# The order of a preparation stage: four small loads on ScalarE's queue, and the first weights split ahead of the second chunk of x

## The chip, the cores and the metric

The kernel runs on the eight cores of one Trainium2 chip. The metric is the device time in microseconds of the slowest core, the median of several runs. In every core TensorE multiplies, VectorE and ScalarE work on tiles and empty the accumulators (PSUM), GpSimd (POOL in the profile) does elementwise work in SBUF, and SyncE (SP) issues DMAs and does nothing else here. ScalarE can issue DMAs too, from its own queue. The engines run their own instructions in order and wait for one another by semaphores.

## What is computed

One transformer layer: a layer norm, and on its result attention with a relative bias beside a feed-forward net with binarised weights; both are added to x. Here x is 4 x 2048 x 256, with 16 heads of 16 channels and 1024 hidden channels.

```
xn = layernorm(x)                               # over 256 channels
q, k, v = xn @ Wq + bq, xn @ Wk + bk, xn @ Wv + bv
energy = q k^T + bias_table[clip(i - j + N - 1)]
att = softmax(energy / (sqrt(256) * clip(temperature, 0.1, 10)))
attn = (att @ v) @ Wp + bp
h = gelu(xn @ binarize(w1)^T + b1)
ffn = h @ binarize(w2)^T + b2
out = x + attn + ffn
```

## The kernel before

Two cores share a batch: each has half of its tokens (1024) as queries and all 2048 as keys. The tokens are cut into four chunks of 512, taken in CHUNK_ORDER (0, 2, 1, 3); in the functions below, i counts chunks in that order. The kernel has a preparation, and then a steady part, in which a written plan (STEPS) interleaves maxima, scores, exponentials, products with v and the feed-forward net. Only the preparation, some 40 us long, is touched by the change.

Precision comes from splitting: a float32 matrix is held as a high and a low float16 part, and a product is three matmuls over two halves of the channels, six in all. To split the weights they are first scaled by a power of two that depends on the largest weight, bias and table entry. So the preparation is this:

- moments_of(i) on VectorE waits for chunk i of x and takes its statistics; root(i) on ScalarE takes the square root; weigh(i) on VectorE makes the scale and shift; normalise(i) on ScalarE applies them; turn_x(i) on TensorE transposes the chunk (eight transposes); take_high(i) on ScalarE and take_low(i) on VectorE empty PSUM into the two parts.
- largest() on VectorE waits until seven loads are there (w_loaded: three weights, temperature, bias table, bq, bk) and finds the largest values, writing them into w_diag with two tensor_scalar instructions (L860, L862); spread_bound() on TensorE brings the result to all partitions; inverse() on VectorE makes the factor from it.
- w_part on ScalarE and split_w on VectorE make the high and low part of one weight matrix. factors() on VectorE makes the factors of the biases and of q.
- early_qk(i) on TensorE is one projection of EARLY = k0, q0, k2, k1, k3, q1 (letter and chunk). It needs the split weights and take_low of its chunk. take_early(i) on ScalarE adds the bias, part_of(i) on VectorE and low_early(i) on GpSimd make its two parts, and load_first(i) on SyncE copies these into the stacks that the maxima read. The first maximum waits for the copies of k0, q0 and k2.
- scale_bias and split_bias on GpSimd scale the table for the bias, after factors(). GpSimd begins with memsets, the last two of them on k_stack (L1071).
- Behind the sixth projection the plan starts: split_w("v") on VectorE, and eight value projections on TensorE (L484) with maxima (L506) between them.

Each engine goes through these calls in a fixed order, written by hand, and the calls of SyncE stand in the order of its DMAs. x_turned, xn_ok and the like are counting semaphores, so that each engine waits only for what a call needs, but also for every call ahead of it on its own engine.

Of the kernel before, what the change touches and what calls it, by code (L numbers as in the profile page):

```python
# [19 lines left out]
P = 128  # L20
# [155 lines left out]
def build(nc, x, wq, bq, wk, bk, wv, bv, wp, bp, tab, temperature, w1t, b1, w2t, b2, out):  # L176
    with ExitStack() as ctx:
# [138 lines left out]
        def row_on_all(v):  # L316
            return bass.AP(tensor=v.tensor, offset=v.offset, ap=[[0, P], [1, v.shape[0]]])
# [8 lines left out]
        def _(sp):  # L326
# [9 lines left out]
            def load_first(i):  # L336
# [4 lines left out]
                for half in range(2) if what == "q" else (c // QCHUNKS,):  # L341
# [5 lines left out]
            sp.dma_start(w_qkv[:, 1], weight(wk)).then_inc(w_loaded, 16)  # L347
            sp.dma_start(w_qkv[:, 0], weight(wq)).then_inc(w_loaded, 16)
            sp.dma_start(w_qkv[:, 2], weight(wv)).then_inc(w_loaded, 16)
            sp.dma_start(scale[:, :], row_on_all(temperature)).then_inc(w_loaded, 16)  # L350
            sp.dma_start(tab_in, tab).then_inc(w_loaded, 16)
            sp.dma_start(bqk_col[:, 0, :], bq.rearrange("(k p) -> p k", p=P),
                         allow_slow_non_contiguous=True).then_inc(w_loaded, 16)
            sp.dma_start(bqk_col[:, 1, :], bk.rearrange("(k p) -> p k", p=P),
                         allow_slow_non_contiguous=True).then_inc(w_loaded, 16)
            for c in CHUNK_ORDER[1:]:
                load_x(c)
            sp.dma_start(bv_row[:, :], row_on_all(bv)).then_inc(rows_loaded, 16)
# [80 lines left out]
        def _(pe):  # L439
            def turn_x(i):  # L440

                pe.wait_ge(xn_ok, i + 1)
                at_least(pe, xt_low_ok, KT * (i - 1))
                for k in range(KT):
                    for t in range(TPC):
                        last = pe.transpose(ps[:, 2 * (i % 2) + k, t * P:(t + 1) * P],  # L446
                                            xn[:, i % 2, t, k * P:(k + 1) * P], ident[:, :])
                    last.then_inc(x_turned, 1)
# [17 lines left out]
            def early_qk(i):  # L466
                what, c = EARLY[i]
                pe.wait_ge(w_split, SPLIT_ORDER.index(what) + 1)
                pe.wait_ge(xt_low_ok, KT * (CHUNK_ORDER.index(c) + 1))
                at_least(pe, prep_taken, i - 3)  # L470
                project_qk(4 + i % 4, what, c, 0).then_inc(prep_ready, 1)
# [154 lines left out]
            pe.wait_ge(ident_ok, IDENTS)  # L626
            turn_x(0)
            spread_bound()
            turn_x(1)
            early_qk(0)  # L630
            early_qk(1)
            early_qk(2)
            turn_x(2)
            turn_x(3)
# [31 lines left out]
        def _(act):  # L666
            def root(i):
                act.wait_ge(var_ok, i + 1)
                act.activation(std[:, i, :], moments[:, i, :, 1], ACT.Sqrt,
                               bias=eps_col[:, 0:1]).then_inc(std_ok, 1)  # L670

            def normalise(i):

                act.wait_ge(rstd_ok, i + 1)
                at_least(act, x_turned, KT * (i - 1))
                for t in range(TPC):
                    last = act.activation(xn[:, i % 2, t, :], x_in[:, TPC * CHUNK_ORDER[i] + t, :], ACT.Identity,  # L677
                                          scale=rstd[:, i, t:t + 1], bias=shift[:, i, t:t + 1])
                last.then_inc(xn_ok, 1)

            def w_part(what):
                act.wait_ge(inverse_ok, 1)
                which = "qkv".index(what)
                act.activation(w_high[:, which], w_qkv[:, which], ACT.Copy,
                               scale=w_inverse[:, 0:1]).then_inc(w_high_ok, 1)

            def take_high(i):
                for k in range(KT):
                    act.wait_ge(x_turned, KT * i + k + 1)
                    act.activation(xt_high[:, CHUNK_ORDER[i], k, :], ps[:, 2 * (i % 2) + k, :], ACT.Copy,  # L690
                                   scale=X_SCALE).then_inc(xt_high_ok, 1)
# [11 lines left out]
            def take_early(i):  # L703
                act.wait_ge(factors_ok, 1)
                act.wait_ge(prep_ready, i + 1)
                take_qk(i, EARLY[i][0], 0, 4 + i % 4).then_inc(prep_taken, 1)
# [48 lines left out]
            def gelus(place, f, ms):  # L755
# [5 lines left out]
                                          bias=b1_col[:, m:m + 1], scale=gelu_scale[:, m:m + 1])  # L761
                last.then_inc(ring_taken, 1)

            root(0)
            normalise(0)
            root(1)
            normalise(1)
            take_high(0)
            root(2)
            w_part("k")  # L770
            w_part("q")
            take_high(1)
            normalise(2)
            take_early(0)
            root(3)
            take_early(1)
            normalise(3)
            take_high(2)
            take_early(2)
# [22 lines left out]
        def _(dve):  # L802
# [190 lines left out]
            weigh(0)  # L993
            largest()
            moments_of(1)
            weigh(1)
            moments_of(2)
            inverse()
            take_low(0)
            factors()  # L1000
            split_w("k")
            split_w("q")
            weigh(2)
            take_low(1)
            moments_of(3)
            part_of(0)
            weigh(3)
            part_of(1)
            take_low(2)
# [27 lines left out]
        def _(pool):  # L1037
# [63 lines left out]
            def low_early(i):  # L1101
                what, c = EARLY[i]
                pool.wait_ge(high_ok, i + 1)
                low_part(i, what, c, 0)
# [67 lines left out]
            ones_beside_v()  # L1172
            ones_of_stacks()
            low_early(0)
            scale_bias()
            low_early(1)
            low_early(2)
            low_early(3)
            split_bias()
# [60 lines left out]
```

## Time and profile before

| what | us |
|---|---|
| median of 3 runs | 474.81 (473.87 to 475.31) |
| profiled span of the slowest core, core 4 | 472.9 |
| profiled spans of cores 0 to 7 | 468.9, 472.3, 472.1, 472.1, 472.9, 472.4, 470.3, 471.2 |
| TensorE busy over the span | 434.2 (92%) |
| VectorE busy | 380.7 (80%) |
| ScalarE busy | 352.6 (75%) |
| GpSimd busy | 202.0 (43%) |

The span runs from the first to the last instruction of a core, in one profiled execution; that execution has no time apart from its spans. The runs are measured on their own. In the first 38 us TensorE is busy for under half of the time, while in nearly all of the steady part it is at 90% or more. In the profile L12 is line 12 of the kernel, and a time such as 24.06 is counted from the start of the span.

### The profile page before, as it was taken

The page shows a single profiled execution, that of the slowest core. Times are in us where ns is not written, and L with a number is a line of the kernel's source. Part 1 is how long each engine was busy: PE and PEld are TensorE (multiplying, and loading weights), DVE is VectorE, ACT ScalarE, POOL GpSimd, SP SyncE. Part 2 cuts the span into 40 slices and gives each one's busy share as a digit, 9 for nine tenths or more (in the row PEclk, how much of TensorE's full clock was granted, in tenths as well). Part 3 has the DMA queues.
Part 4 walks back from the last instruction along what each step waited for, and adds up shares of the span by engine and source line. Part 5 has one row for each costly group of instructions (what it writes and reads, how often), then busy time and mean ns, then how long its engine had stood idle before and what let it go on. Part 6 is the DMA issues. An engine that isn't in the chain of part 4 may idle for free.

```text
span 472.9 us, 8367 instructions; the slowest of 8 cores (468.9 to 472.9 us)
## 1 busy us (share of the span) xinstructions
PE 434.2 (92%) x2924; PEld 138.6 (29%) x2924; DVE 380.7 (80%) x818; ACT 352.6 (75%) x377; POOL 202.0 (43%) x288
## 2 busy tenths in 40 slices
PE   0387998999999999999999999999999999999996
PEld 0233642222223222253223222222222222223534
DVE  1976868999996987958996978999999999999123
ACT  3466667878788889846788889878878787878480
POOL 8148166222222594846222684852222222223252
PEclk9998998999999999999999999999999999999999
DMA  6913423231314122140313131232231413100002
GB/s 174 271 36 86 73 44 71 78 79 34 90 23 91 24 68 45 35 78 2 91 31 83 23 89 25 36 78 44 70 72 41 90 26 90 23 2 1 2 1 89
DMA packets 26777, 28.51 MB, mean 60 GB/s; under 512 B 5376, under 2 KB 19456, under 8 KB 26736
## 3 DMA queue, kind: packets, MB, share of 16 engines
q1 hardware_dynamic: 26736, 27.99, 26.7%
q8 instruction: 23, 0.38, 0.3%
q14 instruction: 18, 0.15, 0.1%
HBM read 20.36 MB, written 1.20 MB: 46 GB/s over the span
## 4 chain that ended last, share of the span: by engine, by line
PE 53%; DVE 38%; issue 4%; ACT 3%; DMA 2%; SPq 1%; ACTq 0%
DVE peaks L925 32%; PE ps L550 14%; PE ps L506 13%; PE ps L527 6%; PE ps L462 4%; PE ps L534 3%; PE ps L484 3%; PE ps L600 2%; DMA bqk_col<-in_bk 2%; PE ps L620 2%; PE ps L589 2%; PE ps L601 1%; PE ps L590 1%; ACT exps L724 1%; PE ps L560 1%
## 5 line engine op out<-in xcount | busy, mean ns | idle before, releaser
L724 ACT ACTIVATE exps<-ps,exp_scale 128x1024 f32<-128x1024 f32 x256 | 272.4, 1112 | 69.8 <-PE ps L527 47.9
L925 DVE TENSOR_REDUCE peaks<-ps 128x1 f32<-128x512 f32 x448 | 281.9, 680 | 23.1 <-PE ps L506 21.9
L506 PE MATMUL ps<-k_stack,q_stack 48*128 48x512 f16 x512 | 164.9, 386 | 6.6 <-DVE peaks L925 3.2
L527 PE MATMUL ps<-q_stack,k_stack 50*128 50x512 f16 x512 | 147.7, 382 | 2.0 <-ACT q_part L695 0.7
L550 PE MATMUL ps<-exps,v_ones 128*32 128x512 f32 x1024 | 136.4, 605 | 0.0
L1143 POOL TENSOR_SCALAR peak_rest<-peak 128x4 f32<-128x4 f32 x32 | 7.1, 222 | 205.0 <-DVE peak L930 205.0
L506 PEld LDWEIGHTS ps<-k_stack,q_stack 48*128 48x128 f16 x512 | 41.3, 93 | 170.9 <-DVE peaks L925 137.6
L922 DVE CUSTOM_DVE_ANT_0 ps<-ps,bias_max 128x512 f32<-128x512 f32 x64 | 43.5, 702 | 19.5 <-PE ps L506 19.5
L1117 POOL TENSOR_TENSOR early<-early 128x512 f16<-128x512 f32 x32 | 37.1, 1159 | 2.5
L1048 POOL TENSOR_TENSOR early<-early,zero_col 128x512 f16<-128x512 f32 x32 | 33.3, 1039 | 11.4 <-DVE x_in L949 7.7
L527 PEld LDWEIGHTS ps<-q_stack,k_stack 50*128 50x128 f16 x512 | 30.5, 94 | 17.3 <-ACT exps L724 6.3
L550 PEld LDWEIGHTS ps<-exps,v_ones 128*32 128x32 f32 x1024 | 20.1, 108 | 29.8 <-issue 29.8
L731 ACT ACTIVATE early<-ps 128x512 f32<-128x512 f32 x32 | 19.2, 600 | 3.5 <-PE ps L550 3.5
L534 PE MATMUL ps<-bias_exp,flip 128*128 128x128 f16 (+1 forms) x128 | 21.7, 251 | 0.0
L446 PE MATMUL ps<-ident,early 128*128 128x128 f32 x32 | 6.0, 351 | 14.8 <-ACT early L677 14.8
L1153 POOL TENSOR_TENSOR hid_parts<-early,hid_parts 128x512 f16<-128x512 f32 x16 | 18.5, 1155 | 1.3
L1098 POOL TENSOR_TENSOR k_part<-qk_val,k_part 128x512 f16<-128x512 f32 x8 | 9.7, 1217 | 19.2 <-DVE k_part L841 17.4
L1048 POOL TENSOR_TENSOR hid_parts<-early,zero_col 128x512 f16<-128x512 f32 x16 | 16.6, 1039 | 1.3
L1151 POOL TENSOR_TENSOR early<-early,hid_inverse 128x512 f32<-128x512 f32 x16 | 16.6, 1039 | 0.0
L560 PEld LDWEIGHTS ps<-fold,early 128*128 128x128 f16 x256 | 8.5, 96 | 26.1 <-DVE peaks L925 24.3
L600 PE MATMUL ps<-sign,hid_parts 128*128 128x256 bf16 x64 | 14.5, 273 | 0.7 <-issue 0.6
L601 PE MATMUL ps<-sign,hid_parts 128*128 128x256 bf16 x64 | 14.4, 273 | 0.0
(136 smaller groups left out, 389.1 us busy)
## 6 DMA issues: line engine op xcount, KB each, us to landing
bias_max<-bias_dram SPq DMA_DIRECT2D x16, 640.0 KB, 4.7
bias_exp<-bias_dram SPq DMA_DIRECT2D x16, 256.0 KB, 4.2
x_in<-in_x SPq DMA_DIRECT2D x4, 512.0 KB, 9.7
q_stack<-q_part SPq DMA_DIRECT2D x30, 64.0 KB, 2.3
k_stack<-k_part SPq DMA_DIRECT2D x30, 64.0 KB, 2.3
k_stack<-k_part SPq DMA_DIRECT2D x34, 32.0 KB, 2.0
q_stack<-q_part SPq DMA_DIRECT2D x34, 32.0 KB, 2.0
hid_parts<-in_w1t SPq DMA_DIRECT2D x1, 1024.0 KB, 7.0
```

The source lines that it names most:

```text
L506: pe.matmul(ps[:, max_slot(place), :], q_stack[rows, n % SLOTS, queries], k_stack[rows, n % SLOTS, pair * CHUNK:(pair + 1) * CHUNK], start ...
L527: last = pe.matmul(ps[:, bank + b, :], k_stack[rows, n % SLOTS, i * P:(i + 1) * P], q_stack[rows, n % SLOTS, c * CHUNK:(c + 1) * CHUNK], s ...
L534: last = pe.matmul(ps[:, bank + b, 0:width], flip16[:, :], bias_exp[:, n % 2, 2 * half + part, 2 * P - width:2 * P], start=False, stop=par ...
L550: last = pe.matmul(ps[g * VCOLS:(g + 1) * VCOLS, ATT_BANK, :], v_ones[:, key_tile, n, :], exps[:, tile % RING, :], start=quad == 0, stop=q ...
L600: pe.matmul(dst, hid_high[:, m, cols], sign2[:, m, :], start=m == 0, stop=False)
L601: last = pe.matmul(dst, hid_low[:, m, cols], sign2[:, m, :], start=False, stop=m == HT - 1)
L724: act.activation(exps[:, at:at + len(tiles), :], ps[:, bank:bank + len(tiles), :], ACT.Exp, scale=exp_scale[:, 0:1]).then_inc(ring_taken, 1)
L731: act.activation(att, ps[:, ATT_BANK, :], ACT.Copy).then_inc(att_copied, 1)
L922: dve.tensor_tensor_reduce(out=src, in0=src, in1=near, scale=1.0, scalar=-3.0e38, op0=ALU.add, op1=ALU.max, accum_out=into).then_inc(unit_ ...
L925: dve.tensor_reduce(into, src, AX.X, ALU.max).then_inc(unit_done, 1)
L1048: return pool.tensor_tensor(to, what, zero_col[:, 0:1].to_broadcast([P, what.shape[1]]), ALU.add)
L1117: pool.tensor_tensor(att_parts[:, 1, :], att, att_parts[:, 0, :], ALU.subtract).then_inc(att_split, 1)
```

## The change

Four things are reordered; no instruction is added or removed.

- The loads of temperature, table, bq and bk leave SyncE's queue and stand at the head of ScalarE's program, biases first.
- TensorE runs the first two projections ahead of turn_x(1) in place of behind it.
- VectorE runs inverse() right behind moments_of(1), and the splits of the k and q weights ahead of factors() and moments_of(2); part_of(0) goes ahead of moments_of(3).
- ScalarE takes take_high(0) ahead of root(1), the high parts of the weights ahead of normalise(1), and take_high(1) and take_early(0) ahead of normalise(2), take_early(1) ahead of root(3). GpSimd runs low_early(1) ahead of scale_bias().

```diff
             sp.dma_start(w_qkv[:, 2], weight(wv)).then_inc(w_loaded, 16)
-            sp.dma_start(scale[:, :], row_on_all(temperature)).then_inc(w_loaded, 16)
-            sp.dma_start(tab_in, tab).then_inc(w_loaded, 16)
-            sp.dma_start(bqk_col[:, 0, :], bq.rearrange("(k p) -> p k", p=P),
-                         allow_slow_non_contiguous=True).then_inc(w_loaded, 16)
-            sp.dma_start(bqk_col[:, 1, :], bk.rearrange("(k p) -> p k", p=P),
-                         allow_slow_non_contiguous=True).then_inc(w_loaded, 16)
             for c in CHUNK_ORDER[1:]:
                 load_x(c)
...
             turn_x(0)
             spread_bound()
-            turn_x(1)
             early_qk(0)
             early_qk(1)
+            turn_x(1)
             early_qk(2)
...
+            act.dma_start(bqk_col[:, 0, :], bq.rearrange("(k p) -> p k", p=P),
+                          allow_slow_non_contiguous=True).then_inc(w_loaded, 16)
+            act.dma_start(bqk_col[:, 1, :], bk.rearrange("(k p) -> p k", p=P),
+                          allow_slow_non_contiguous=True).then_inc(w_loaded, 16)
+            act.dma_start(scale[:, :], row_on_all(temperature)).then_inc(w_loaded, 16)
+            act.dma_start(tab_in, tab).then_inc(w_loaded, 16)
             root(0)
             normalise(0)
+            take_high(0)
             root(1)
-            normalise(1)
-            take_high(0)
-            root(2)
             w_part("k")
             w_part("q")
+            normalise(1)
+            root(2)
             take_high(1)
+            take_early(0)
             normalise(2)
-            take_early(0)
+            take_early(1)
             root(3)
-            take_early(1)
             normalise(3)
             take_high(2)
             take_early(2)
...
             largest()
             moments_of(1)
+            inverse()
             weigh(1)
-            moments_of(2)
-            inverse()
             take_low(0)
-            factors()
             split_w("k")
             split_w("q")
+            factors()
+            moments_of(2)
             weigh(2)
             take_low(1)
+            part_of(0)
             moments_of(3)
-            part_of(0)
             weigh(3)
...
             low_early(0)
+            low_early(1)
             scale_bias()
-            low_early(1)
             low_early(2)
```

## Rows read from the trace of the kernel before

**Rows 1.** Spans of the cores: core, us, mean granted clock of TensorE.

```profile
core 0: 468.9 us, clock 1.000
...
core 3: 472.1 us, clock 0.992
core 4: 472.9 us, clock 0.993
```

**Rows 2.** The chain of waits that ended last, core 4: start us, us, what.

```profile
4.24 7.73 DMA bqk_col<-in_bk
...
15.55 1.32 DVE stats L815 x4
...
17.64 0.19 DVE rstd L824
...
18.01 1.33 DVE stats L815 x4
...
19.74 0.32 DVE bound L867
...
22.06 0.06 DVE scale L880
...
23.34 0.67 DVE w_low L907
...
24.06 5.31 PE ps L462 x12
...
35.65 2.76 PE ps L462 x12
...
38.48 0.79 ACT qk_val L695
...
42.18 2.06 PE ps L484 x12
```

**Rows 3.** Timeline of ScalarE on core 3, at take_early(5).

```profile
37.37 0.78 ACT L695 ACTIVATE qk_val<-ps,bqk_col,q_factor 128x512 f32<-128x512 f32 x1 [0.61 <-PE ps L462]
```

**Rows 4.** Timeline of core 4, 0 to 15 us: start us, us, engine, line.

```profile
2.28 0.47 SPq L349 DMA_DIRECT2D early<-in_wv  x1
...
8.69 5.36 POOL L1071 MEMSET k_stack<- 32x3072 f16 x2
...
11.99 1.22 DVE L852 TENSOR_REDUCE ends<-early 128x1 f32<-128x1024 f32 x1 [3.50 <-DMA bqk_col<-in_bk]
...
14.87 0.29 DVE L860 TENSOR_SCALAR qk_val<-ident,ends 128x128 f32<-128x128 f32 x1
```

**Rows 5.** DMA issues of core 4: count, KB each, median us to landing.

```profile
early<-in_wv SPq DMA_DIRECT2D x1, 256.0 KB, 5.9
```

**Rows 6.** Timeline of VectorE on core 6, 8 to 15 us.

```profile
12.91 1.21 DVE L860 TENSOR_SCALAR qk_val<-ident,ends 128x128 f32<-128x128 f32 x1
...
14.37 0.74 DVE L815 BATCH_NORM_STATS2 stats<-x_in 128x6 f32<-128x256 f32 x2
```

**Rows 7.** Timeline of TensorE on core 4.

```profile
30.52 1.04 PE L446 MATMUL ps<-ident,early 128*128 128x128 f32 x8
...
43.18 0.42 PE L484 MATMUL ps<-w_low,xt_high 128*128 128x256 f16 x1
...
46.38 0.27 PE L484 MATMUL ps<-w_low,xt_high 128*128 128x256 f16 x1
```

**Rows 8.** Timeline of ScalarE on core 4, 29 to 35 us.

```profile
29.46 0.78 ACT L695 ACTIVATE qk_val<-ps,bqk_col,q_factor 128x512 f32<-128x512 f32 x1 [1.25 <-PE ps L462]
...
30.14 2.06 ACT L677 ACTIVATE early<-x_in,shift,rstd 128x256 f32<-128x256 f32 x4
...
32.10 1.06 ACT L690 ACTIVATE xt_high<-ps 128x512 f16<-128x512 f32 x2
...
33.06 0.68 ACT L695 ACTIVATE qk_val<-ps,bqk_col 128x512 f32<-128x512 f32 x1
...
33.63 1.08 ACT L690 ACTIVATE xt_high<-ps 128x512 f16<-128x512 f32 x2
```

## The prediction

> **What bounds the kernel now.** I first read the spans of the cores [rows 1], since the time is that of the slowest. Core 4 is the slowest with 472.9 us, core 3 has 472.1 and core 0 468.9, so a gain on core 4 alone is worth 0.8 us at most. The measured median, 474.81 us, lies 1.9 us over the profiled span of 472.9; no separate time of the profiled execution is given, so I sum in spans and add 1.9 at the end.
>
> Then the chain that ended last, up to the steady part [rows 2]. It starts with the load of bk (issued 4.24, landed 11.97), goes through VectorE to the first projection on TensorE at 24.06, through ScalarE's last early bias (38.48) and the split of the v weights to the v projections at 42.18. From there on the two kernels issue the same instructions in the same order, so what the change is worth is how far it moves the start of take_early(5), 38.48 on core 4 and 37.37 on core 3 [rows 2, 3]. Everything behind it follows: on core 3 it is 472.1 - 37.4 = 434.7 us, on core 4 472.9 - 38.5 = 434.4.
>
> **The small loads.** w_loaded wants seven loads; on SyncE the last, bk, lands at 11.97 and VectorE had then been idle for 3.50 us, since 8.49 [rows 2, 4]. Moved to ScalarE's queue the four are issued from about 0.7 us on, some 0.5 us apart. Had bk its old 7.73 us to landing, it would be there at 1.2 + 7.7 = 8.9. The v weights, issued at 2.28 and 5.9 us on the way [rows 4, 5], land at 8.2. So largest() could start at about 8.9, 3.1 us earlier on core 4.
>
> It can't use all of that. Its tensor_scalar into w_diag (L860) starts 2.88 us after its first reduction [rows 4]. On core 6, whose loads came earlier, it started at 12.91, took 1.21 us in place of 0.29 and ended at 14.12, just after GpSimd's two memsets of k_stack (8.69 + 5.36 = 14.05), and the next statistics started at 14.37 [rows 4, 6]. The Trainium skill (SBUF — State Buffer, "SBUF: two separate sides") has VectorE and GpSimd share a port pair that one instruction holds exclusively; the rows agree for this form, and by that rule 14.37 would stay the floor. I take 14.37 as the new start of the second chunk's statistics on every core: 1.1 us gained on core 4 (15.55 in the chain, some 0.1 after the true start), and nothing on core 3, which is 1.1 us ahead of core 4 at take_early(5) and so, by the same steps, has its statistics at 14.4 already. Bounds: without the floor the start would be 8.9 + 3.5 = 12.4 (another 2.0 us); with the small loads late by up to 2 us it is still 14.37, as the statistics follow largest()'s start by 3.5 us (15.55 - 11.99 on core 4), which leaves it until 10.9.
>
> The small loads now stand beside the first chunk of x and the weights. The Trainium skill (DMA: Bandwidth & Descriptors, "Issuing engines are not separate DMA queues") says that both queues run on the same 16 engines and interleave; that would bring x later, not the sum, for those 2 us cover it. ScalarE's issue time, four times 0.5 us, lies in time before the first root, whose result VectorE has used by 8.49, and is hidden; SyncE's later loads leave 1.9 us earlier, and nothing waits for them.
>
> **To the first projection.** From the statistics VectorE now runs: moments_of(1) 19.74 - 18.01 = 1.73 (18.01 is where weigh's 0.37 from 17.64 ends), inverse() and take_low(0) together 22.06 - 19.74 = 2.32, weigh(1) 0.37, the first split_w 24.06 - 23.34 = 0.72 [rows 2]. moments_of(2) (1.73) and factors() (23.34 - 22.06 = 1.28) are out of the way. The first matmul comes at 14.37 + 1.73 + 2.32 + 0.37 + 0.72 = 19.5, 4.6 us earlier than core 4's 24.06 and 3.5 earlier than on core 3. ScalarE's w_part("k") fits under take_low(0), as it did.
>
> **Where that gain goes.** turn_x(1) used to lie ahead of the two projections, in time in which TensorE had nothing to do. Now it stands behind them. The twelve matmuls take 5.31 us [rows 2], so they end at 24.8. Half of the turn's 1.04 us [rows 7] brings the first half of chunk 1 at 25.4. Behind it ScalarE now has one unbroken chain, and it is what I take for the new bound. Start to start, from rows 8 and 2: take_high 33.06 - 32.10 = 0.96; take_early(k) 33.63 - 33.06 = 0.57; normalise 32.10 - 30.14 = 1.96; take_early(1) 30.14 - 29.46 = 0.68. So take_high(1) 0.96, take_early(0) 0.57, normalise(2) 1.96, take_early(1) 0.68, root(3) 0.30 and VectorE's weigh 0.4 (nearly its 0.37 above), normalise(3) 1.96, take_high(2) 0.96, take_early(2) 0.57: 8.36 us, and take_high(3) starts at 33.8. Before, it started at 33.63 [rows 8]: take_high(1) and the wait for the projections lay elsewhere, and the queue had gaps that are now filled the wrong way. VectorE's moments_of(2), factors and moments_of(3) lie under these steps: factors end at 21.5, moments_of(2) at 23.2, moments_of(3) at about 29.5, each ahead of its root.
>
> From take_high(3) to take_early(5) nothing is changed: 38.48 - 33.63 = 4.85 us. GpSimd's scale_bias behind low_early(1), in place of ahead of it, lets the q rows leave SyncE's queue before the bias store; the last k rows of the first set follow at about the old time (35.9 then, 35.9 now), so the first maximum, which waits for them, is not the bound. low_early(0) to split_bias and SyncE's loads cost nothing more while ScalarE's chain covers them; were that cover gone, scale_bias would cost its 2.1 us.
>
> The sum: take_early(5) at 33.8 + 4.85 = 38.6 on all cores. Core 4 is unchanged (+0.1), core 3 comes 1.2 us later and becomes the slowest: 38.6 + 434.7 = 473.3, **+0.4 us**.
>
> **TensorE's clock.** The twelve matmuls of the first two projections took 5.31 us, the twelve from 35.65 on 2.76 [rows 2]: 1.2 GHz first and 2.4 GHz then. It also fell again: after 38.4 TensorE did little but a pair of matmuls until 42.18; at 43.18 a 256-column matmul took 0.42 us, and at 46.38 0.27 again [rows 2, 7]. The new order makes a second thin stretch: early_qk(2) needs take_low(1), so it runs from 27.2 to 28.6; early_qk(3) needs take_low(2) and starts at 34.0. Between lie 5.4 us with nothing but two turns of 1.04 us. Before, the like gap was some 3.6 us long (the first turn in it starts at 30.52 [rows 7]), and the clock held: the matmuls from 35.65 on are fast. If it falls now, a slow stretch of some 3.5 us (42.9 to 46.4) lies on early_qk(3) to (5); at half speed it loses at most 1.75 us there, and nothing if it lies ahead of them. With eight cores falling at different moments the slowest pays most of it: I take 1.2. The slow case of both projections staying slow, 5.31 against 2.76, is 2.5 us.
>
> **The rivals.**
> - *The clock falls in the thinned stretch* (forecast): 473.3 + 1.2 = 474.5, with 1.9 around it 476.4. For it: a similar gap made it fall. Against: the turns also occupy TensorE. Chance 0.45.
> - *The clock holds*: 473.3 + 1.9 = 475.2, +0.1%. Chance 0.27.
> - *Other side: the memset doesn't hold up largest().* The mechanism is the port wait at L860; if w_diag is made before it, the statistics start at 12.4, 2.0 us earlier, which takes all cores to 471.3 + 1.9 = 473.2, or 0.3% faster. It decides if both tensor_scalars end before 11.4, where the first half of the memset ends, that is if the loads are there by 8.1. The weights alone need 8.2, so it is near, but must hold on the slow cores all. Chance 0.13.
> - *The later slow stretch is gone*, as TensorE comes to the v projections sooner after other work. Core 0 had none and needed 468.9 - 37.4 = 431.5 us behind take_early(5): 38.6 + 431.5 + 1.9 = 472.0. It must be so on all eight. Chance 0.05.
> - *Slow all through* early_qk(3) to (5): 473.3 + 2.5 + 1.9 = 477.7, up to 478.5 with a turn at half speed (0.9 more) as well. Chance 0.10.
>
> That the small loads don't do what they say is inside the first two: by the floor they are worth little on half of the cores anyway.
>
> **How the numbers follow.** A measurement here tells about 0.3%, 1.4 us: under 473.4 is faster, over 476.2 slower. The likeliest case gives 476.4, its own range 475.5 to 477.3. Faster takes the third and fourth rivals, 0.18. The clock-holds case and the light end of the forecast (a slow stretch that costs under 1.0) make 0.37 for no change; the rest, 0.45, is slower. The range of 8 in 10 goes from 473.1 to 478.0.
>
> **What would show it.** Right: L852 starts near 9, L860 ends at 14.1 and the statistics of the second chunk start at 14.4 on all cores; the first L462 at 19.5; take_high(3) starts near 33.8; take_early(5) near 38.6 or, with the clock down, 39 to 40; among the matmuls of early_qk(3) to (5) some of 0.63 us. Wrong: statistics earlier than 14.3; a turn that isn't waited for; ScalarE with gaps between 25.4 and 33.8; or a part behind take_early(5) that differs from 434.7 by more than 0.5 us.

## The result

The changed kernel takes 476.91 us (median of 10 runs, 475.68 to 477.91), the kernel before 475.04 on the same chip (10 runs, 473.87 to 476.08). The ratio is 1.0037, with a 95% interval of [1.0022, 1.0053]: slower by 1.8 us, just over what can be told from no change. The forecast was 476.4. The profiled execution took 476.75 us, with a slowest span of 474.8 (forecast 474.5). The size came out, but not by all the steps: two of them were wrong, in opposite directions. All ratios here compare executions in which neither die (cores 0 to 3, cores 4 to 7) ran clearly longer, at a lower granted clock, than the other.

The page of the kernel after; the second row is the granted clock in 40 slices, and in the queue row stand packets, MB and the share of the 16 DMA engines:

```profile
PE 433.3 (91%) x2924; PEld 138.9 (29%) x2924; DVE 380.0 (80%) x818; ACT 352.8 (74%) x377; POOL 202.2 (43%) x288
...
PEclk9997999999999999999999999999999999999999
...
q10 hardware_dynamic: 720, 0.04, 0.1%
```

The busy times are those of before within 1 us. The queue q10 is new; it is ScalarE's, with the four small loads. Where the time went is seen in the chain of waits of core 4, the slowest, up to the value projections, and in the table of all cores below it:

```profile
2.34 11.10 DMA exps<-in_tab
13.46 1.22 DVE ends L852
...
17.02 1.32 DVE stats L815 x4
...
22.06 5.30 PE ps L456 x12
27.36 0.84 PE ps L440 x4
28.22 0.46 ACT xt_high L684
...
35.25 1.97 PE ps L440 x8
37.22 4.52 PE ps L456 x18
41.81 0.79 ACT qk_val L689
...
45.72 2.74 PE ps L478 x12
```

Against [rows 2]: largest() starts at 13.46 and not at 11.99, although the small loads were issued earlier. The second chunk's statistics follow 1.5 us later than before, yet the first projection comes at 22.06, 2.0 us earlier than 24.06. At take_early(5), 41.81 for 38.48, all of that and 3.3 us more are gone. Behind the twelve matmuls (still at 1.2 GHz, 5.30 us) the chain goes through turn_x(1), ScalarE's row of calls and a slow turn_x(3) (1.97 us at 35.25), where before it went from the projections at 24.06 to fast ones at 35.65.

All eight cores, with the starts read from their timelines (us):

| core | statistics of chunk 2, before / after | first projection | take_early(5) | after: rest of the span | span |
|---|---|---|---|---|---|
| 0 | 14.4 / 14.4 | 23.0 / 19.5 | 37.4 / 39.0 | 434.6 | 468.9 / 473.5 |
| 1 | 16.8 / 17.5 | 25.4 / 22.6 | 39.2 / 43.8 | 430.8 | 472.3 / 474.5 |
| 2 | 14.4 / 15.7 | 23.0 / 20.8 | 37.4 / 41.1 | 430.8 | 472.1 / 471.8 |
| 3 | 14.4 / 16.7 | 23.0 / 21.9 | 37.4 / 40.9 | 432.9 | 472.1 / 473.7 |
| 4 | 15.5 / 16.9 | 24.1 / 22.1 | 38.5 / 41.8 | 433.0 | 472.9 / 474.8 |
| 5 | 14.8 / 15.1 | 23.4 / 20.2 | 37.9 / 39.3 | 432.8 | 472.4 / 472.1 |
| 6 | 14.4 / 14.4 | 23.0 / 19.5 | 36.8 / 39.2 | 430.3 | 470.3 / 469.5 |
| 7 | 15.6 / 15.9 | 24.2 / 21.0 | 38.1 / 40.1 | 432.8 | 471.2 / 472.9 |

**The loads.** Why largest() is late stands in the issue of the later chunks of x on core 4 (timeline, before and then after), and in its landings (KB, us from issue to landing):

```profile
4.75 4.57 SPq L328 DMA_DIRECT2D x_in<-in_x  x3
```

```profile
3.58 5.53 SPq L328 DMA_DIRECT2D x_in<-in_x  x3
```

```profile
early<-in_wv SPq DMA_DIRECT2D x1, 256.0 KB, 9.3
...
exps<-in_tab ACTq DMA_DIRECT2D x1, 32.0 KB, 11.1
...
bqk_col<-in_bk ACTq DMA_DIRECT2D x1, 1.0 KB, 5.5
```

The biases came in 5.5 us, sooner than the 7.73 reckoned with. But the table is now the last of the small loads and needs 11.1 us, where it needed 5.4 on SyncE's queue before:

```profile
exps<-in_tab SPq DMA_DIRECT2D x1, 32.0 KB, 5.4
```

The v weights need 9.3 us in place of 5.9 [rows 5]. SyncE, freed of four issues, puts the three other chunks of x (512 KB each) on the way from 3.58 on, 1.2 us earlier than before.

On core 0 the loads were in time, and the floor is seen as on core 6 before [rows 6]:

```profile
9.45 1.22 DVE L852 TENSOR_REDUCE ends<-early 128x1 f32<-128x1024 f32 x1 [1.28 <-DMA exps<-in_tab]
...
12.33 1.80 DVE L860 TENSOR_SCALAR qk_val<-ident,ends 128x128 f32<-128x128 f32 x1
...
14.37 1.40 DVE L815 BATCH_NORM_STATS2 stats<-x_in 128x6 f32<-128x256 f32 x4
```

**ScalarE and TensorE.** On core 4 ScalarE runs from take_high(1) to take_high(3) with no gap but the 0.44 us of weigh(3), in 36.63 - 28.22 = 8.41 us:

```profile
28.22 1.08 ACT L684 ACTIVATE xt_high<-ps 128x512 f16<-128x512 f32 x2 [2.20 <-PE ps L440]
...
33.13 2.07 ACT L671 ACTIVATE early<-x_in,shift,rstd 128x256 f32<-128x256 f32 x4 [0.44 <-DVE shift L825]
...
36.63 1.22 ACT L684 ACTIVATE xt_high<-ps 128x512 f16<-128x512 f32 x2
```

TensorE meanwhile waits for normalise(3), 2.27 us between turn_x(2) and turn_x(3), and comes back at half speed:

```profile
31.89 1.09 PE L440 MATMUL ps<-ident,early 128*128 128x128 f32 x8
35.25 1.97 PE L440 MATMUL ps<-ident,early 128*128 128x128 f32 x8 [2.27 <-ACT early L671]
...
37.52 0.63 PE L456 MATMUL ps<-xt_low,w_high 128*128 128x512 f16 x1
...
38.33 0.38 PE L456 MATMUL ps<-xt_high,w_high 128*128 128x512 f16 x1
```

Before, turn_x(3) took 1.09 us behind 0.70 us of idle time, and the matmuls behind it 0.38 us each:

```profile
32.25 1.09 PE L446 MATMUL ps<-ident,early 128*128 128x128 f32 x8 [0.70 <-ACT early L677]
```

The same stretches by the granted clock (length, PE busy and count, clock, DMA share, GB/s; 0.50 is 1.2 GHz, 1.00 is 2.4 GHz, and between lie stretches with some of both), core 4 after:

```profile
31.60:35.25 3.65, 1.23 (x9) 0.95 0.05 14
35.25:41.70 6.45, 6.45 (x28) 0.77 0.29 53
```

and core 4 before:

```profile
34.00:38.40 4.40, 4.21 (x20) 1.00 0.29 55
...
42.20:46.00 3.80, 3.80 (x21) 0.60 0.09 23
```

The stretch at 1.2 GHz now lies on the last three early projections (on core 4 on turn_x(3) and the first three matmuls behind it) and not only on the value projections. Some of it is a shift: it is there on cores 0, 1, 2, 4 and 6, and on cores 1, 2 and 6 the rest of the span is 2.3 to 3.9 us shorter than on the same core before.

That shift doesn't explain core 4, where the value projections are slow in both kernels and the rest is still 1.4 us shorter, nor cores 3 and 5 (1.8 and 1.7 us shorter than before), where no early projection is slow. There another slow stretch is gone, deep in the steady part. TensorE on core 4 before, and after:

```profile
74.00:77.00 3.00, 2.88 (x8) 0.50 0.19 34
```

```profile
74.00:77.00 3.00, 1.53 (x8) 1.00 0.57 164
```

Before, cores 2 to 5 have it, four of the five slowest; after, only core 0. With none, one or both of the later stretches the rest of the span was 431.5, 433.1 to 433.5 and 434.4 to 434.7 us before, and 430.3 to 430.8, 432.8 to 433.0 and 434.6 us after. What brings the one near 74 us isn't shown.

On the mean over the eight cores the statistics come 0.8 us later, take_high(3) another 1.2 us, take_early(5) another 0.8 us (the slow matmuls), and the rest is 1.5 us shorter: 1.3 us in all. That is one execution of each; over the ten of the changed kernel the mean span is 472.7 us, for 470.7 to 470.9 in the executions of the kernel before beside the experiments.

### The profile page after: what moved, and what is told of

It reads as the page before. It is cut to its first block, busy times and chain, and to the rows that moved or that the text cites. A ratio compares the mean times of both kernels' runs of the same rounds, so it can differ in the third digit from the quotient of the medians.

```text
span 474.8 us, 8367 instructions; the slowest of 8 cores (469.5 to 474.8 us)
## 1 busy us (share of the span) xinstructions
PE 433.3 (91%) x2924; PEld 138.9 (29%) x2924; DVE 380.0 (80%) x818; ACT 352.8 (74%) x377; POOL 202.2 (43%) x288
## 4 chain that ended last, share of the span: by engine, by line
PE 53%; DVE 37%; ACT 4%; issue 3%; DMA 2%; ACTq 0%
DVE peaks L925 32%; PE ps L544 14%; PE ps L500 13%; PE ps L521 6%; PE ps L456 4%; PE ps L528 3%; PE ps L478 3%; DMA exps<-in_tab 2%; PE ps L594 2%; PE ps L614 2%; PE ps L583 2%; PE ps L595 1%; PE ps L584 1%; ACT exps L718 1%; PE ps L554 1%
## 5 line engine op out<-in xcount | busy, mean ns | idle before, releaser
L922 DVE CUSTOM_DVE_ANT_0 ps<-ps,bias_max 128x512 f32<-128x512 f32 x64 | 43.5, 702 | 19.5 <-PE ps L500 19.5
L1048 POOL TENSOR_TENSOR early<-early,zero_col 128x512 f16<-128x512 f32 x32 | 33.3, 1040 | 11.4 <-DVE x_in L949 7.6
L528 PE MATMUL ps<-bias_exp,flip 128*128 128x128 f16 (+1 forms) x128 | 21.7, 251 | 0.0
L1098 POOL TENSOR_TENSOR k_part<-qk_val,k_part 128x512 f16<-128x512 f32 x8 | 9.7, 1218 | 21.0 <-DVE k_part L841 19.1
L1048 POOL TENSOR_TENSOR hid_parts<-early,zero_col 128x512 f16<-128x512 f32 x16 | 16.7, 1041 | 1.3
L456 PE MATMUL ps<-xt_high,w_high 128*128 128x512 f16 x24 | 10.4, 431 | 6.4 <-DVE w_low L907 3.8
L594 PE MATMUL ps<-sign,hid_parts 128*128 128x256 bf16 x64 | 14.5, 273 | 0.7 <-issue 0.6
```

The source lines that it names most:

```text
L456: last = pe.matmul(ps[:, bank, :], w[:, which, k, j * P:(j + 1) * P], xs[:, c, k, :], start=at == 0, stop=at == len(todo) - 1)
L528: last = pe.matmul(ps[:, bank + b, 0:width], flip16[:, :], bias_exp[:, n % 2, 2 * half + part, 2 * P - width:2 * P], start=False, stop=par ...
L594: pe.matmul(dst, hid_high[:, m, cols], sign2[:, m, :], start=m == 0, stop=False)
L922: dve.tensor_tensor_reduce(out=src, in0=src, in1=near, scale=1.0, scalar=-3.0e38, op0=ALU.add, op1=ALU.max, accum_out=into).then_inc(unit_ ...
L1048: return pool.tensor_tensor(to, what, zero_col[:, 0:1].to_broadcast([P, what.shape[1]]), ALU.add)
```

## The experiments

All ratios are against the kernel before, run beside them on the same chip. e1 to e4 shared a chip, and so did e5 to e8 and e9 to e11, each time another; e12 ran on a fourth.

**e1_loads.** The old order with only the loads moved.

```diff
-            sp.dma_start(scale[:, :], row_on_all(temperature)).then_inc(w_loaded, 16)
...
+            act.dma_start(bqk_col[:, 0, :], bq.rearrange("(k p) -> p k", p=P),
...
             root(0)
```

> Only the four small loads move to ScalarE's queue; every order of calls is that of before. In the changed kernel largest() began at 13.46 us on core 4 (11.99 before) and at 14.01 on core 1, because the table, last on ScalarE's queue, landed 11.1 us after its issue. Theory A (the loads and the order each cost something): largest() starts at 11.5 to 14 on most cores, and the time is 0.2 to 0.4% over before. Rival B (the new order alone is at fault, the loads are neutral in sum): ratio 1.000 within 0.1%, largest() on average where it was. Rival C (the loads alone are at fault): ratio 1.004, the whole of the change.

Measured: 476.39 us, ratio 1.0029 [1.0012, 1.0047]. largest() starts at 12.55, 10.89, 9.99, 12.54, 14.17, 11.07, 10.30 and 13.62 on the eight cores, later than before on five of them (11.9 for 11.4 on the mean). The moved loads alone make the kernel slower. On cores 0 and 7, where TensorE waited 1.2 us ahead of turn_x(3), the early projections were slow too, in the old order.

**e2_order.** The changed kernel with the loads back on SyncE: only the order. Its diff against the kernel before is the change's second half.

> Only the orders of calls change; the four small loads stay on SyncE's queue. Theory A: largest() starts as before (10 to 13 us), the first projection 5.1 us behind the second chunk's statistics (8.6 before), but take_early(5) 24.2 us or more behind them against 23.0 before, so the time is 0.1 to 0.3% over before. Rival B: ratio 1.004. Rival C: ratio 1.000 or under it, down to 0.993 if the 3.5 us gained at the first projection were kept.

Measured: 476.40 us, ratio 1.0029 [1.0012, 1.0046]. The first projection follows the statistics by 5.13 us on all cores (8.6 before), and take_early(5) by 24.2 to 25.2 (22.4 to 23.0 before). On core 2, its slowest, TensorE has the wait and the slow matmuls again, with all loads on SyncE's queue:

```profile
33.89 1.09 PE L446 MATMUL ps<-ident,early 128*128 128x128 f32 x8 [2.28 <-ACT early L677]
...
37.44 0.63 PE L462 MATMUL ps<-xt_low,w_high 128*128 128x512 f16 x1
```

So the order costs on its own, and about as much as the loads.

**e3_order_norm2.** e2 with normalise(2) ahead of take_high(1) and take_early(0).

```diff
             root(2)
+            normalise(2)
             take_high(1)
             take_early(0)
-            normalise(2)
             take_early(1)
```

> As e2_order, and normalise(2) runs ahead of take_high(1) and take_early(0) on ScalarE. In the changed kernel ScalarE idles 2.2 us ahead of take_high(1), waiting for TensorE's turn, while the scale and shift for normalise(2) are ready. If the unbroken chain on ScalarE bounds the preparation, take_early(5) comes 1.5 to 2 us earlier than in e2_order and the ratio is 0.3 to 0.4% lower, at 0.997 to 0.999. If something else bounds it (VectorE, the stack loads), it is that of e2_order within 0.1%.

Measured: 478.09 us, ratio 1.0080 [1.0056, 1.0105]: a miss. The edit was to shorten ScalarE's chain, but on core 4 ScalarE then waits for VectorE:

```profile
31.02 0.30 ACT L669 ACTIVATE std<-moments,eps_col 128x4 f32<-128x4 f32 x1 [1.69 <-DVE moments L818]
```

take_high(1) is later, so take_low(1), and moments_of(3) behind it on VectorE, are later, and root(3) with them. ScalarE's chain is thus half of a loop that goes through VectorE; shortening one half lengthens the other. That explains why take_early(5) gains nothing (24.8 us behind the statistics on the mean, 24.6 in e2), not why the time grew. The growth lies behind take_early(5), 434.0 us on the mean for 432.7 in e2: cores 2, 4 and 7 have a slow stretch of some 7 us from 42 on and another between 74 and 82 us.

**e4_hold.** The changed kernel, in which SyncE holds the later chunks of x back until the first is there.

```diff
+            sp.wait_ge(x_loaded[CHUNK_ORDER[0]], 16)
             for c in CHUNK_ORDER[1:]:
                 load_x(c)
```

> The changed kernel, in which SyncE waits for the first chunk of x to land before it issues the three other chunks. Theory D (the small loads and the v weights are late because the big loads of x now share the DMA engines with them): the table lands by 9 to 10 us, largest() starts at 9 to 10.5, the statistics of the second chunk at 14.4 on all cores, and the time is 0.2 to 0.4% under the changed kernel. Rival E (the small loads are slow on ScalarE's queue by themselves, or slow everything by their number): largest() still starts at 12 to 14 and the time stays at 1.004 of before. In both the second chunk itself lands later, near 12 to 14.

Measured: 475.59 us, ratio 1.0014 [0.9993, 1.0035]. The table's landing on core 4:

```profile
exps<-in_tab ACTq DMA_DIRECT2D x1, 32.0 KB, 8.3
```

The table needs 8.3 us in place of 11.1; largest() starts by 11.42 on every core, and the statistics at 14.37 to 14.39 on seven of eight (14.90 on core 0). So the big loads held up the small ones, and the floor of 14.37 is real. But of the 5.7 us that the table had lost against its old 5.4, the hold gives back 2.8; for the other 2.9 the runs leave open whether it is the queue, its place beside the weights, or the held loads, which on core 4 left at 8.36, still ahead of the table's landing at 10.6. The time is 0.2% under the changed kernel, and the intervals of the two overlap.

**e5_order_fill.** e2 with twelve matmuls that nobody reads between turn_x(2) and turn_x(3).

```diff
             turn_x(2)
+            fill(12)
             turn_x(3)
```

> e2_order (the new orders, the loads as before) with twelve matmuls of 512 columns more between turn_x(2) and turn_x(3), whose result nobody reads: they fill 2.6 us in which TensorE waits. Theory A (part of the order's cost is a slow stretch of TensorE's clock that the thinned preparation brings on the last three early projections): no 0.63 us matmuls in early_qk(3) to (5) on any core, the mean over the spans 0.3 to 0.7 us under that of e2_order (471.8), ratio 1.000 to 1.002. Rival F (the order's cost is the chain through ScalarE alone): same spans as e2_order, ratio 1.003.

Measured: 476.79 us, ratio 1.0039 [1.0022, 1.0056]. Core 4:

```profile
31.69 1.04 PE L446 MATMUL ps<-ident,early 128*128 128x128 f32 x8
33.44 0.38 PE L462 MATMUL ps<-xt_high,w_high 128*128 128x512 f16 x1 [0.71 <-DVE xt_low L838]
...
41.66 0.42 PE L484 MATMUL ps<-w_high,xt_low 128*128 128x256 f16 x1
```

The turn and the early projections are fast, take_early(5) comes 0.7 us earlier behind the statistics than in e2 (mean over the cores), and the value projections are slow (0.42 us, 0.27 at full clock) behind 3.47 us of idle time. The early matmuls did as expected, the time didn't: the mean over the spans is 472.7, over the 471.8 of e2 and not under it. The slow stretch had moved: the value projections are slow on all eight cores, on four of them for some 7 us, and those four are slow again between 74 and 82 us. Part of the loss is the filling's own: its 2.75 us are longer than the wait of 2.28, so that turn_x(3) now comes behind the filling.

**e6_fill_v.** The kernel before, with 14 unread matmuls ahead of the first value projection.

```diff
                 elif kind == "v":
+                    if args[0] == 0:
+                        pe.wait_ge(prep_taken, 4)
+                        fill(14)
                     values(*args)
```

> The kernel before, with fourteen such unread matmuls between the first maxima and the first value projection, where TensorE waits some 3.4 us for the split of the v weights. If that wait brings the slow stretch seen at 42 to 46 us on seven of eight cores, it is gone: 0.27 us for the value matmuls everywhere, the mean over the spans 1 to 1.5 us lower (470.9 before), ratio 0.996 to 0.998. If the slow stretch comes for another reason, nothing changes, ratio 1.000.

Measured: 473.80 us, ratio 0.9975 [0.9958, 0.9992]. The value matmuls take 0.27 us on all eight cores; the stretch near 74 us stays on three of them. The slow stretch at the value projections is worth 1.2 us in the old order.

**e7_hold_fill.** The old order with the loads on ScalarE's queue, the hold of e4 and the filling of e6.

> The order of calls of before, the small loads on ScalarE's queue, the other chunks of x issued only once the first has landed (as e4_hold), and the fourteen unread matmuls of e6_fill_v. If the loads then all land by 11 us, the second chunk's statistics start at 14.4 on all cores, which is 0.6 us under the mean of before; with e6's gain the ratio is 0.994 to 0.997, under that of e6_fill_v by 0.1 to 0.2%. If the hold costs what it gives, the ratio is that of e6_fill_v.

Measured: 473.59 us, ratio 0.9969 [0.9950, 0.9987]. Statistics at 14.37 on seven of eight cores, spans of 469.0 to 470.5. It is the fastest version of this study and faster than both kernels, but not separable from e6: what the hold and the moved loads add to the filling isn't shown by the time.

**e8_late_memset.** e7, in which GpSimd waits for inverse() before its memsets of v_ones and k_stack.

```diff
+            pool.wait_ge(inverse_ok, 1)
             ones_beside_v()
             ones_of_stacks()
```

> e7_hold_fill, and GpSimd's memsets of v and of the k stack wait until inverse() is done. If they are what holds VectorE's tensor_scalar in largest() until 14.1, it takes 0.29 us on every core and the statistics of the second chunk start 3.5 us behind largest(), at 12.7 to 14 in place of 14.4: about 0.8 us earlier, ratio 0.1 to 0.2% under e7_hold_fill. If another thing sets 14.37 (the second chunk of x landing), the statistics stay there and the ratio too.

Measured: 477.35 us, ratio 1.0053 [1.0032, 1.0075], where a gain was expected. VectorE on core 5:

```profile
12.01 0.29 DVE L869 TENSOR_SCALAR qk_val<-ident,ends 128x128 f32<-128x128 f32 x1
...
12.60 1.40 DVE L824 BATCH_NORM_STATS2 stats<-x_in 128x6 f32<-128x256 f32 x4
...
19.61 2.06 DVE L893 TENSOR_SCALAR bqk_col<-bqk_col,qk_scale 128x4 f32<-128x4 f32 x1
...
21.71 2.67 DVE L896 TENSOR_SCALAR bqk_col<-bqk_col,scale 128x2 f32<-128x2 f32 x1
```

and GpSimd on the same core:

```profile
18.13 3.52 POOL L1084 MEMSET v_ones<- 128x4096 f32 x1 [13.08 <-DVE w_inverse L884]
21.70 5.36 POOL L1080 MEMSET k_stack<- 32x3072 f16 x2
```

Without the memset the statistics start at 12.60, under the floor. But the memsets now lie beside factors(), whose instructions end where a memset ends (21.7, then 24.4): 12.7 us from the statistics to the first projection in place of 8.6. At this place the wait costs more than it gave back; beside instructions that don't wait for a memset (see the last section) it wasn't tried.

**e9_order_hold_fill.** The changed kernel with the hold and the filling of e7; against e7 it differs by the order alone.

> The changed kernel with the later x loads held until the first chunk has landed, and 14 unread matmuls ahead of the first value projection: the new order with its loads in time and its later slow stretch filled. Theory (the order itself loses 1 to 2 us between the second chunk's statistics and take_early(5), wherever the clock falls): statistics at 14.4, first projection at 19.5, take_early(5) at 38.4 to 39.7, and a time some 1 to 1.5 us over that of the old order with the same loads, hold and filling (0.9969 of the kernel before): 474.8, ratio 0.9995. Rival (the order costs only through the late loads and the clock's second fall): as fast as that one, ratio 0.997.

Measured: 474.92 us, ratio 1.0004 [0.9989, 1.0019], where 474.8 was expected. The order costs some 0.35% also when the loads are nearly in time and the value projections' stretch is filled (take_early(5) at 38.7 to 41.4, against 36.8 to 38.5 in e7). On the mean over the cores, statistics to take_high(3) takes 19.1 us for 17.8, and from there to take_early(5) 5.9 for 5.2: some two thirds of the order's cost are the chain and one third the clock. The two ran on different chips, each against the kernel before, and their intervals just miss each other.

**e10_turn_first.** e7 with only VectorE's early splits (and take_high(0) ahead of root(1), root(2) behind take_high(1)); turn_x(1) stays ahead of the projections.

```diff
             weigh(1)
-            moments_of(2)
             inverse()
             take_low(0)
-            factors()
             split_w("k")
             split_w("q")
+            factors()
+            moments_of(2)
             weigh(2)
```

> The old order with loads, hold and filling as in the fastest version so far, and in it only VectorE's early splits (inverse, take_low(0), both splits, then factors and moments_of(2)) with take_high(0) ahead of root(1) and root(2) behind take_high(1); turn_x(1) and normalise(1) stay ahead of the projections. Theory (VectorE's work up to moments_of(3) is a fixed sum, and turn_x(1) behind the projections is what loses): the first projection starts at 20.4 in place of 23.0, moments_of(3) ends at 27.8, take_early(5) comes at 37.3, as in the old order and 1 to 2 us earlier than in the new; ratio 0.997. Rival (the early splits themselves lose, as chunk 2's statistics come behind them): take_early(5) at 38.4 or later, ratio 0.999 or more. Second rival (an earlier projection is worth its lead): take_early(5) at 35 to 36, ratio under 0.994.

Measured: 475.87 us, ratio 1.0025 [1.0008, 1.0042]: neither theory. With the statistics at 14.37 the first projection starts at 20.8 and take_high(3) at 32.9, within 1 us of e7; but take_early(5) comes at 38.3 to 39.7, not at 37.3. On all eight cores turn_x(3) waited 3.05 us for normalise(3), took 1.9 to 2.0 us, and slow matmuls followed; what is lost against 37.3 lies behind take_high(3), as in e11.

**e11_factors.** e7 with factors() behind both splits.

> The fastest version so far with one edit: factors() behind both split_w calls on VectorE. Theory (two limits lie close together, the projections' end and VectorE's moments_of(3)): first projection 1.3 us earlier, at 21.7; take_early(1) 1.3 us earlier, normalise(3) held by weigh(3) so that take_early(5) gains 0.5 to 1.0 us, at 36.4 to 36.9; ratio 0.995 to 0.9965. Rival (VectorE's sum is all): take_early(5) unchanged at 37.4, ratio 0.997.

Measured: 474.73 us, ratio 0.9999 [0.9983, 1.0016], so it seems to lose what e7 had won (the intervals touch, and e7 ran on another chip), and neither theory's ratio came. The first projection is at 21.7, as expected, 1.3 us earlier. Core 5 of it:

```profile
26.70 1.04 PE L441 MATMUL ps<-ident,early 128*128 128x128 f32 x8
30.60 1.80 PE L441 MATMUL ps<-ident,early 128*128 128x128 f32 x8 [2.86 <-ACT early L680]
32.49 0.59 PE L457 MATMUL ps<-xt_high,w_high 128*128 128x512 f16 x1
```

and core 5 of e7:

```profile
28.81 1.04 PE L441 MATMUL ps<-ident,early 128*128 128x128 f32 x8
30.59 1.09 PE L441 MATMUL ps<-ident,early 128*128 128x128 f32 x8 [0.75 <-ACT early L680]
32.49 0.38 PE L457 MATMUL ps<-xt_high,w_high 128*128 128x512 f16 x1 [0.80 <-DVE xt_low L841]
```

This is the clearest pair of the study. turn_x(3) starts at the same 30.6 in both, since it waits for normalise(3), which in e11 waits 0.68 us for VectorE's weigh(3). The last instruction of weigh(3), the shift, takes 1.06 us here, and in e7 and the kernel before too, in place of 0.16 in the changed kernel: GpSimd's low_early(0) runs beside it (27.26 to 28.42 in e11), and both end together. The earlier projections only lengthen TensorE's wait ahead of it, 2.86 us for 0.75, and the clock falls: 0.59 us a matmul for 0.38, and take_early(5) at 37.47 for 36.82. It fell on all eight cores of e11, and on two of e7 (cores 0 and 2, waits of 1.26 and 1.16 us, take_early(5) at 38.3); so the longer wait makes the fall commoner, and isn't its only condition.

**e12_factors_fill.** e11 with the twelve unread matmuls between the turns.

> The last version (old order with loads on ScalarE's queue, hold, filling ahead of the first value projection, factors() behind the splits) with 12 more unread matmuls between turn_x(2) and turn_x(3), where TensorE stood idle for 3.05 us and its clock then fell. Theory (the lead at the first projection was lost to the clock alone, which fell in the wait for turn_x(3)): turn_x(3) takes 1.04 to 1.1 us in place of 1.97, the 18 matmuls behind it 0.38 us each, take_early(5) comes at 36.9 where the statistics start at 14.4 (37.5 to 39.6 before), and with the filling ahead of the value projections the slow stretch doesn't come back behind them: ratio 0.996 (0.994 to 0.998). Rival (the slow stretch only moves, as in the new order with the same twelve matmuls): the six early projections fast, but value projections of 0.42 us, ratio 1.000 as without them.

Measured: 489.47 us (488.17 to 490.89 in eight runs), ratio 1.0312 [1.0285, 1.0338], the ratio from the three in which both dies had slow cores. As expected, turn_x(3) takes 1.04 to 1.09 us, all 18 matmuls behind it 0.38, and take_early(5) is at 36.8 on the cores with the statistics at 14.4. What neither theory had: in every one of the eight executions two to four cores were slow, always both of a pair (0 and 1, 2 and 3, and so on), in changing pairs. In the profiled one it was the pair 0 and 1. Core 0:

```profile
60.00:80.00 20.00, 18.59 (x85) 0.76 0.34 66
...
150.00:180.00 30.00, 29.91 (x179) 0.81 0.27 48
```

and core 3:

```profile
80.00:240.00 160.00, 156.47 (x1083) 1.00 0.22 53
```

The granted clock of core 0 is a steady 0.81, neither of the two levels, over most of the time from 46 us into the stretch from 180 to 210 us (0.87 there), and its span is 486.2 us against 469.4 of core 3. The twelve executions of e11, without the twelve matmuls, end at 476.9 us at most, and on e12's own chip the kernel before never did this; e11 wasn't run on that chip, so the twelve matmuls are the likely cause and not a proven one. What sets it off I can't tell from one such kernel.

## Why the prediction was right, and where not

- **The small loads (wrong).** Forecast: all there by 8.9. Measured: largest() starts at 9.5 to 14.0, on core 4 at 13.46. The step that failed is the sentence that sharing the DMA engines "would bring x later, not the sum". It named the sharing and put it on the wrong side: the later chunks of x left 1.2 us earlier (1.9 was forecast), and it was the table and the v weights that waited. The sum had terms for bk and the v weights and none for the table, the last to leave: it took 11.1 us, 5.4 before. The Trainium skill (DMA: Bandwidth & Descriptors, "Issuing engines are not separate DMA queues") has both queues run on one set of engines; the 11.1 us of the table here, and 8.3 with the big loads held (e4), agree. Alone this is 1.0029 (e1).
- **The floor at 14.37 (right, where it applied).** Core 0 and core 6 show it, e4 and e7 on seven of eight cores, and e8 goes under it once the memsets are away. The Trainium skill (SBUF — State Buffer, "SBUF: two separate sides") has one instruction hold the port pair of VectorE and GpSimd; that factors() in e8 ends where the memsets end, at 21.7 us, agrees. That it would hold on all cores fell with the loads: core 4 came at 16.9. (In the third rival, both tensor_scalars end before 11.4 only with the loads there by 7.8, not 8.1: [rows 4] and 15.55 put the end of the second 3.56 us behind largest()'s start.)
- **5.1 us from the statistics to the first projection (right).** 5.12 to 5.14 on all cores. The first projection came 1.1 to 3.5 us earlier than before and still gained nothing.
- **The gain given back in ScalarE's chain (right in size).** 8.36 forecast, 8.41 on core 4; first projection to take_high(3) 14.6 for 14.3. On core 0, where the first projections were faster, it is 13.3. e3 shows that the bound isn't ScalarE's alone, and e10 and e11 that weigh(3) on VectorE, itself held up beside GpSimd, holds normalise(3) just as closely.
- **TensorE's clock (right in place, size spread).** Slow matmuls among early_qk(3) to (5) on five cores. From take_high(3) to take_early(5) it is 4.84 to 4.85 us on cores 3, 5 and 7, as forecast without the clock, and 5.2 to 6.8 on the others: 0.3 to 1.9 us, for the 1.2 taken.
- **The rest of the span (wrong).** 434.7 forecast, 430.3 to 434.6 measured. The prediction took core 3's 434.7 as fixed. It held two slow stretches, that of the value projections and one near 74 us that the prediction didn't see, and neither is fixed: on cores 1, 2 and 6 a stretch on the early projections stands in for the first, and the second is gone on all four cores that had it and came on core 0. The prediction's fourth rival thus came true on three cores, where it asked for eight.
- **The sum on core 4:** 16.9 + 5.1 + 14.6 + 5.2 + 433.0 = 474.8. Forecast for the slowest core: 14.4 + 5.1 + 14.3 + 4.85 + 1.2 + 434.7 = 474.5. The loads (+2.6) and the chain (+0.3) were cancelled by the rest of the span (-1.7, about what the absent stretch near 74 us is worth) and by the clock on the early projections (-0.9). The size is in good part a hit by luck. That the gain is given back is not: e2, with the loads as before, shows it by itself (1.0029).

The loads (1.0029) and the order (1.0029) each cost alone; together it is 1.0037, less than their sum, though the intervals leave room for it.

## What to carry to other kernels

Moving small loads to a second queue also moves everything behind them on the first one: look at which big transfers now leave earlier, and try to hold those back by a wait, as e4 and e7 do; here that brought the landings back in part, and the time by less than the runs can tell. Before an operation is pulled ahead, ask which wait ends last at the next meeting point; if it is another engine's work (here normalise(3)), the lead becomes idle time, and on TensorE that idle time can be paid for a second time in the clock. Before a span behind the change is taken as fixed, look whether it is the same on all cores. Unread matmuls in a gap must be measured over the whole kernel: the same means gave -0.25% in one place, nothing in another and +3% in a third.

## What the runs showed of the hardware

- A 32 KB load took 11.1 us to landing beside three loads of 512 KB that left 1.2 us behind it, 8.3 with these held back, and 5.4 on the first queue ahead of them; a 1 KB load issued 1.1 us before it took 5.5.
- Instructions of 128 x 2 and 128 x 4 elements on VectorE (0.23 us each in e7) took 2.1 to 2.7 us beside a GpSimd memset (e8), while the splits of the weights (1.41 us) and the reductions (1.22 us) beside the memsets kept their length.
- A VectorE instruction of 128 x 4 elements with two inputs (the shift of weigh(3)) took 1.06 us beside a GpSimd tensor_tensor and 0.16 without (kernel before, e7, e11 against the changed kernel).
- In e6 and e7 TensorE waited 0.3 to 1.3 us ahead of turn_x(3); on thirteen of sixteen cores the matmuls behind it took 0.38 us, and on three, with waits of 1.16 to 1.26 us, they went to 0.63. In e11 it waited 1.9 to 3.1 us and all eight cores went to 0.63. In the changed kernel it waited 2.3 us on every core, and three of eight kept 0.38 us. Between early_qk(2) and early_qk(3) it did nothing but turns, on the cores where the clock fell and on those where it held.
- A slow stretch near 74 us, in the steady part, came on cores 2 to 5 of the kernel before and on core 0 of the changed one, and was worth 0.9 to 1.8 us by the rest of the span of cores with and without it.
- The granted clock of the profile reads 1.00 on the first projections of the kernels before and after although their matmuls take 0.63 us; there the duration tells the clock, not the row.
- With 12 + 14 matmuls added (e12), pairs of neighbouring cores ran at a granted clock of about 0.81 for over 120 us, which cost 16 us of the span.
